# Value and denominator matmuls of a unit in one run at its sixth score

## The diff under test

The values of both key tiles of the unit before come one behind the other after the sixth score; in odd units the denominators of the quad before come right behind them, also after the sixth score. The end of the block stays. Semaphores and the other engines' programs are unchanged.

```diff
-    SHARE_AT, VALUES_AT = (2, 5), 2
+    SHARE_AT, VALUES_AT = (2, 5), 5
...
-                        if q % HG == VALUES_AT and u > 0:
-                            values(u - 1, q // HG)
-
-                    if u % 2 and u > 1:
-                        denominators(u // 2 - 1)
+                        if q == VALUES_AT and u > 0:
+
+                            values(u - 1, 0)
+                            values(u - 1, 1)
+                            if u % 2 and u > 1:
+                                denominators(u // 2 - 1)
```

## What the kernel has to compute

```python
q, k, v = heads(layernorm(x) @ Wq.T + bq), heads(ctx @ Wk.T + bk), heads(ctx @ Wv.T + bv)
scores = einsum('bhqw,bhkw->bhqk', q, k) / sqrt(32) - 10000.0 * (1.0 - mask)
x = x + tanh(g_xattn) * merge(softmax(scores) @ v)
x = x + tanh(g_ffn) * ffn(layernorm(x))      # ffn: argmax of mask logits, gathered w1 and w2 columns
```

## Where the time went without the edit

| | |
|---|---|
| time before, median of 2 runs | 506.15 us (485.79 to 526.51) |
| profiled execution, its own time | 476.18 us |
| its span on the slowest core | 474.4 us |
| TensorE matmul busy | 422.0 us, 89% |
| VectorE busy | 355.6 us, 75% |
| ScalarE busy | 216.2 us, 46% |
| GpSimd busy | 235.0 us, 50% |
| granted TensorE clock, mean of each core | 0.957 to 0.967 |

### Profiler output for the unedited kernel

The page is one execution under the profiler, slowest core; times in us unless marked ns, Lnnn a source line. Parts: engine busy times, 40 slices in busy tenths (PEclk is TensorE's granted clock), DMA queues, the critical chain, the costliest instruction groups (busy, mean ns, idle before and its releaser), DMA issues. The chain is left out here.

```text
span 474.4 us, 5941 instructions; the slowest of 8 cores (466.9 to 474.4 us)
## 1 busy us (share of the span) xinstructions
PE 422.0 (89%) x2150; PEld 160.5 (34%) x2150; DVE 355.6 (75%) x574; ACT 216.2 (46%) x370; POOL 235.0 (50%) x109
## 2 busy tenths in 40 slices
PE   1969939998699999999999999999735799999997
PEld 0344414443244322222222222222112355555443
DVE  3682219997699698888888888557468988979772
ACT  4435502353234576776776766898544011111111
POOL 1122524485543198888888888999861200101000
PEclk9979969999989999999999999999975899999999
DMA  8728999779973360050004100450010000000000
GB/s 223 232 57 211 238 230 258 216 209 289 281 241 133 99 214 2 1 149 29 2 0 121 58 1 0 91 178 1 0 23 0 1 1 1 23 0 23 0 23 22
DMA packets 28384, 46.05 MB, mean 97 GB/s; under 512 B 4722, under 2 KB 12546, under 8 KB 28226
## 3 DMA queue, kind: packets, MB, share of 16 engines
q1 hardware_dynamic: 21700, 28.90, 23.1%
q0 software_dynamic: 2304, 8.39, 7.2%
q10 hardware_dynamic: 4352, 8.39, 4.9%
HBM read 28.20 MB, written 9.44 MB: 79 GB/s over the span
## 5 line engine op out<-in xcount | busy, mean ns | idle before, releaser
L800 ACT ACTIVATE probs<-banks 128x512 f32<-128x512 f32 x256 | 134.6, 603 | 43.7 <-PE banks L902 42.3
L820 DVE TENSOR_REDUCE maxima<-banks 128x1 f32<-128x512 f32 x142 | 92.2, 687 | 17.9 <-PE banks L885 17.0
L902 PE MATMUL banks<-Q_stack,K_stack 98*128 98x512 f16 x256 | 84.0, 382 | 1.1 <-PEq L252 0.9
L494 DVE TENSOR_REDUCE maxima<-banks 128x1 f32<-128x512 f32 x114 | 70.8, 684 | 15.4 <-PE banks L628 14.6
L912 PE MATMUL banks<-probs,V 128*32 128x512 f32 x512 | 69.9, 611 | 0.6 <-ACT heads L788 0.6
L762 POOL TENSOR_TENSOR quad_sum<-probs 128x1536 f32<-128x1536 f32 (+1 forms) x16 | 50.9, 3182 | 32.0 <-ACT probs L800 31.9
L838 DVE TENSOR_TENSOR banks<-banks,probs 128x512 f32<-128x512 f32 (+1 forms) x59 | 48.3, 818 | 12.0 <-ACT probs L800 11.8
L885 PE MATMUL banks<-K_stack,Q_stack 97*128 97x512 f16 x142 | 54.4, 383 | 1.3 <-DVE maxima L820 0.4
L902 PEld LDWEIGHTS banks<-Q_stack,K_stack 98*128 98x128 f16 x256 | 22.6, 97 | 90.2 <-ACT probs L800 73.3
L356 POOL TENSOR_TENSOR wq_pair<-stage,wq_pair 128x1024 f16<-128x1024 f32 x16 | 33.9, 2120 | 38.4 <-ACT wq_pair L420 38.3
L767 POOL TENSOR_TENSOR quad_sum<-quad_sum,probs 128x1536 f32<-128x1536 f32 (+1 forms) x16 | 50.8, 3177 | 2.3
(11 more groups left out here) (163 smaller groups left out, 637.1 us busy)
## 6 DMA issues: line engine op xcount, KB each, us to landing
stage<-in_w POOLq DMA_DIRECT2D x16, 512.0 KB, 5.9
w_spilled<-wq_pair ACTq DMA_DIRECT2D x16, 512.0 KB, 5.1
K_stack<-w_spilled SPq DMA_DIRECT2D x3, 2048.0 KB, 10.8
stage<-in_ctxT SPq DMA_DIRECT2D x8, 512.0 KB, 8.9
K_stack<-out_h SPq DMA_DIRECT2D x64, 64.0 KB, 4.3
K_stack<-out_l SPq DMA_DIRECT2D x32, 64.0 KB, 4.4
w_l<-w_spilled SPq DMA_DIRECT2D x1, 2048.0 KB, 16.4
stage<-in_WkT SPq DMA_DIRECT2D x2, 512.0 KB, 5.7
```

The lines of the kernel that those rows point to most:

```text
L494: dve.tensor_reduce(maxima[:, g, column:column + 1], bank, AX_X, ALU.max).then_inc(slot_free, 1)
L800: act.activation(probs[:, u % 2, jj, h, :], banks[:, score_bank(SCORES * u + q), :], ACT.Exp).then_inc(exp_done, 1)
L820: dve.tensor_reduce(maxima[:, g, column:column + 1], bank, AX_X, ALU.max).then_inc(slot_free, 1)
L902: pe.matmul(banks[:, score_bank(n), :], K[0:ROWS, g, h, j * P:(j + 1) * P], Q[0:ROWS, g, h, :], start=True, stop=True).then_inc(scores_rea ...
```

## Forecast, written ahead of the run

TensorE, ScalarE and VectorE pace each other through small rings, ScalarE limiting the last group. Losses of 8 and 4 us summed to 12 us slower; added to the median before, rounded down, that gave 516 us, range 484 to 535.

## Timing with the edit

Change in run time: +3.0%.

The kernel after the change took 493.26 us, median of 11 runs (490.2 to 496.49), beside 478.37 us for the kernel before, median of 10 runs (476.97 to 526.51). The ratio is 1.0299, with a 95% interval of 1.0259 to 1.034: the change made the kernel 3% slower. The comparison leaves disturbed runs out; of the two runs of before that stood ahead of the prediction, one at least, 526.51 us, is such a run. The profiled execution took 490.2 us (before: 476.18), its span is 488.4 us (before: 474.4).

The account below looks back on a forecast made before the run.

Parts of the forecast that it names:

- the sum: Whole kernel: 11 us saved on TensorE against longer waits behind long runs, net 12 us slower on the path.
- The base of the forecast: The median before, to which the 12 us slowdown was added, rounded down for GpSimd's slack, giving 516 us.
- long runs starve the rings, and the loop slows: First three groups: joined values outlast banked scores and slots; next slot 0.8 us late after two tiles, 1.65 after three.
- The 0.65 us for a pair of units with slots, 8 us in all: First three groups of heads: late slots lengthen each pair of units by some 0.65 us, 8 us over 12 pairs.
- Length as such: Joined values: two tiles hold TensorE about 1.85 us, 2.7 with denominators, longer than small rings feed ScalarE (1.5 us).
- The last group, 1 us a pair, 4 us: Last group of heads: ScalarE limits, four banks cover 2.0 us of each gap; about 1 us a pair, four pairs.
- GpSimd's slack: Allowance for which the forecast, the sum added to the median before, was rounded down to 516 us.
- The strongest way to the other side: TensorE's saved 11 us set the pace, rings refill at once: 495 or 498 us; faster by over 2% had chance 0.17.
- A join: Joining a run of values to its neighbour saves TensorE about 0.25 us; three per two units, 15 pairs, 11 us.

## Afterwards

### Why the loss was called, and where the sum missed

The main cause of the 3%: the change moved TensorE's value matmuls but not VectorE's two additions per unit. They had stood behind the second and the fifth slot of a unit, in most units the last slot that TensorE made ahead of each short run of values. After the change TensorE makes no slots for 1.86 us (two tiles) or 2.71 us (with denominators), with two slots banked. In 16 of 22 such runs no addition began under the run, in six one did; the rest lay among the slots, where they kept TensorE waiting for banks (13.6 us idle ahead of slots, 0.4 before), while behind the runs VectorE had nothing (34.2 us waiting for slots in all, 17.0 before). With both additions put under the run, and TensorE's order left as after the change, the kernel took 489.18 us beside 489.09 us for the kernel before on the same chip, a ratio of 0.9983 where the change had 1.0299 in the main comparison; the second and third groups of heads took 48.5 and 47.8 us, for 53.2 and 52.0 after the change and 48.9 and 48.0 before, all at the full clock. So nothing is left of the loss of the first three groups, 11.4 us without the stretch at the low clock, once the additions have moved along. What is left, 6.2 us in the last group and 5.0 us back in the tail, nearly cancels, which is why that kernel is level with the one before.

The forecast was 516 us and 493.26 us were measured. Two steps failed, in opposite directions: the base to which the sum was added was 28 us too high, and the difference, 10 us, was 5 us too small, because two of its terms were too small. That 493 us lies in the range of 484 to 535 us is due to the width of the range.

- **The base of the forecast failed.** The sum of 12 us, rounded to 10, was added to 506.15 us, the median of two runs 8% apart; more runs put the kernel before at 478.37 us. That puts the forecast 28 us too high, and the difference (10 forecast, 14.9 measured) takes back 5 of them. Seen afterwards, the profiled execution, 476.18 us, was the better base: with the sum it gives 488.
- **That long runs starve the rings, and the loop slows: right in sign, the waits too small.** VectorE was expected to be late by 0.8 us after a run of two and 1.65 us after one of three; the trace shows 1.14 or 1.15 us after most runs of two (0.90 at the least) and 1.93 to 2.00 after runs of three at the full clock. The step put two slots and an addition, 2.0 us, under each run; when a run began VectorE had in most units 1.36 to 1.42 us of that left, the rest being done.
- **The 0.65 us for a pair of units with slots, 8 us in all: mis-sized.** The three groups took 142.9 us before and 155.9 us after; without the 1.6 us at the low clock that is 11.4 us over 12 pairs, 0.95 us a pair. The two waits were 0.6 to 0.7 us a pair longer than counted, and TensorE's waits ahead of the slots were not counted at all. That the term is no further off may be partly luck: it held VectorE's 5.3 us of work in a unit against 5.42 us from one unit's first values to the next's, but that is a unit with six slots and no denominators; the next, with seven and denominators, took 7.03 us (248.24 to 255.27), the mean is 6.1, and this slack can take part of the lateness up.
- **Length as such was the wrong name for the cause in these groups.** With no run longer than one tile, but the values moved to stand after the fourth and sixth score, they took 52.5 and 51.0 us. With the long run and the additions under it nothing was lost.
- **The last group, 1 us a pair, 4 us: mis-sized.** It cost 6.2 us. The waits were right: ScalarE idled 0.70 us after a run of two and 1.54 us after one of three, where the step's terms (gaps of 2.6 and 3.45 us, 2.0 us covered) give 0.6 and 1.45. But these less the 0.8 us that it waited before are 1.25 us a pair and not 1; measured it is 1.45, 5.8 of the 6.2 us. Here length is the main cause: there are no slots, moving the additions left it at 41.4 us, and four banks of scores (2 us of ScalarE's work) can't cover the run. Joining the two tiles' values alone gave 39.5 us (+4.3), short runs in other places 36.7 us (+1.5), joining the denominators to one tile 35.8 us (+0.6).
- **The end of attention was in the sum only as 2 us, rounded off for GpSimd's slack.** The time from the last score to the last heads fell by 5.0 us, from 8.2 to 3.2, because GpSimd's sums, late before, were in time. Loop +19.2, tail -5.0, the rest -0.2: 14.0 us of span, where the sum had 12.
- **The strongest way to the other side** was that TensorE's saving of 11 us sets the pace, for 495 us, or 498 with half of the last group's loss (by its own terms 497). A join saves about what was expected, 0.12 us after the run (1.86 for 2 x 0.99) and about 0.1 us ahead of it, where 0.25 in all was expected. But even with the additions in place the first three groups gained only 1.3 us (45.3 + 48.5 + 47.8 for 142.9), while VectorE's and ScalarE's waits behind each run stayed: TensorE alone did not set the pace.

The tail, in the trace of before and then of after (L782 adds the bias to x on GpSimd, L767 is the last sum, L918 the denominators):

```profile
334.82 2.53 POOL L782 TENSOR_TENSOR x_f<-x_f,bv_f 128x512 f32<-128x512 f32 x2
...
337.28 2.40 POOL L762 TENSOR_TENSOR quad_sum<-probs 128x1024 f32<-128x1024 f32 x1
...
339.82 2.34 POOL L767 TENSOR_TENSOR quad_sum<-quad_sum,probs 128x1024 f32<-128x1024 f32 x1
342.20 0.16 PEld L918 LDWEIGHTS banks<-quad_sum,selector 128*32 128x32 f32 x8 [3.58 <-POOL quad_sum L767]
```
```profile
350.63 2.50 POOL L782 TENSOR_TENSOR x_f<-x_f,bv_f 128x512 f32<-128x512 f32 x2
...
353.09 2.37 POOL L762 TENSOR_TENSOR quad_sum<-probs 128x1024 f32<-128x1024 f32 x1
...
355.60 2.37 POOL L767 TENSOR_TENSOR quad_sum<-quad_sum,probs 128x1024 f32<-128x1024 f32 x1
...
358.02 0.13 PEld L918 LDWEIGHTS banks<-quad_sum,selector 128*32 128x32 f32 x4 [0.33 <-POOL quad_sum L767]
```

GpSimd's chain is as long as before (7.3 us), but before it ended 4.9 us behind the last score's start (337.3) and after 0.8 us behind it (357.2). Across the kernels the tail is short wherever the last group is long: 8.2, 7.8, 5.5, 4.0 and 3.2 us, on the slowest core, for last groups of 35.2, 35.8, 36.7, 39.5 and 41.4 us. So the gain is the other side of the last group's loss; it was read from the traces and not tested by itself.

### What to carry to other kernels

When a block of work moves on one engine, look for the instructions that another engine does under it, and move them along: their place was a setting too, even if the code has it as a constant of its own. A long run is free only as far as what is banked plus what else the waiting engine can do without it; count both for each engine, at the run's place. Take the difference of a forecast from the trace, and its base from the run that the trace belongs to, not from the median of two runs that disagree.

### What the hardware showed

A short stretch of half clock appeared in the slotted groups of six of the eight cores after the change and in none before. Windows of the slowest core, the column behind POOL being the granted clock:

```profile
270.00:285.00 15.00, 12.92 (x72) 3.56 (x72) 11.86 (x20) 10.05 (x20) 11.85 (x4) 1.00 0.01 4
285.40:288.80 3.40, 3.40 (x17) 0.79 (x19) 1.62 (x3) 0.00 (x0) 3.37 (x1) 0.53 0.00 0
```

From 270 to 285 us the clock was at 2.4 GHz, then for 3.4 us at about half of it, 1.2 GHz; ahead of the fall TensorE had stood idle several times for 0.59 us behind a slot's bank. The stretch covered most of a run of three, which took 285.72 to 289.82, 4.10 us instead of 2.71, and the group grew by 1.6 us (53.6 for 52.0). With the two tiles' values joined and the denominators apart four of eight cores had such a stretch in these groups, in the other five kernels of the experiments and of before none had. The two kernels that had it are those in which TensorE waited longest for slots' banks, 13.6 and 10.4 us (6.9 us at most in the others). Whether these waits are the reason was not tested.

The two chips of the experiments granted most cores a clock between the two levels for the first part, here of the kernel with the additions under the run:

```profile
60.00:160.00 100.00, 95.56 (x353) 38.69 (x352) 77.17 (x119) 31.71 (x41) 49.55 (x34) 0.79 0.79 220
200.00:300.00 100.00, 99.13 (x549) 28.41 (x547) 86.69 (x140) 68.50 (x137) 84.67 (x25) 1.00 0.13 43
```

The 0.79 holds two short falls to half the clock; from 40 to 60 and from 160 to 198 us it was 0.81, and from 199 us on 1.00. The mean clock of most cores was about 0.91, for 0.957 to 0.967 in the main comparison, and the kernel before took 489 and 488 us for 478. The Trainium skill, page "TensorE: Matmul & The Clock Gate", section "Seeing it yourself", names a peak-current limiter that takes a whole die to 13/16 of the clock under dense matmuls on three or more cores. The 0.81 agrees with 13/16; but in this execution two cores of one die kept the full clock while the other two had 0.81, and in the main comparison the same projections ran at 1.00 (75 to 130 us of before), so the runs agree only in part.

A change between score and value matmuls costs time even back to back. A single tile's values hold the next score off for 0.99 us and two tiles' for 1.86, so a tile adds 0.87 us and the change itself 0.12 us; a run also starts 0.31 us behind the last slot, some 0.1 us more than a slot behind a score (0.22 or 0.23). The Trainium skill, page "TensorEngine Tiling (Array Packing)", section "Key Properties", says that a change of tiling mode drains the array. The trace agrees in that each change costs time, 0.12 us behind the run and some 0.1 us ahead of it; it does not show what the array does meanwhile.
